# Projecting k and q of the cross blocks once, and making the rotated halves by copying

### What does this kernel compute?

```python
def rotate_half(x):
    x1, x2 = jnp.split(x, 2, axis=-1)
    return jnp.concatenate([-x2, x1], axis=-1)
q = proj(query, Wq, bq)          # y = x W^T + b, 16 heads of 8
k = proj(key, Wk, bk)
cos, sin = rope_tables(S, Hd)
q = q * cos + rotate_half(q) * sin
k = k * cos + rotate_half(k) * sin
attn = jnp.einsum('bhqd,bhkd->bhqk', q, k) * scale
```

### What does the change do?

A cross block's q and k are projected with one set of weights each; the second product, with the halves exchanged in the weights, is left out. For k, ScalarE copies the product with its bias to the first half of k_rope, SyncE starts two transfers that write it with its partition halves exchanged into the second half, and GpSimd multiplies both by the tables of cosines and sines before it adds them. For q, ScalarE makes the biased copy and two more copies of 64 partitions each, straight from the product to the other 64 partitions; VectorE then multiplies by the tables. The table of steps gains a task k_rope at -41, and k's later tasks move: k_hi from -45 to -39, k_mid from -43 to -37, k_stack from -37 to -34.

```diff
@@ -91,7 +91,7 @@
 
 LOCAL_AT = {"q": -49, "q_hi": -47, "q_mid": -44, "k_stack": -40, "q_stack": -40, "v": -20, "neg_max": -7, "nm_turn": -5, "o_even": 14,
             "o_odd": 18, "norm0": 20, "norm1": 22, "o_turn": 24, "proj": 26, "ln": 27, "y_turn": 29}
-CROSS_AT = {"k": -47, "k_hi": -45, "k_mid": -43, "k_stack": -37, "q": -34, "q_hi": -33, "q_mid": -32, "q_stack": -32, "v": -29,
+CROSS_AT = {"k": -47, "k_rope": -41, "k_hi": -39, "k_mid": -37, "k_stack": -34, "q": -34, "q_hi": -33, "q_mid": -32, "q_stack": -32, "v": -29,
             "neg_max": -7, "nm_turn": -6, "o_even": 13, "o_odd": 18, "norm0": 20, "norm1": 22, "o_turn": 24,
             "proj": 26, "ln": 28, "y_turn": 30, "route": 31, "gates": 33, "w_turn": 35}
 
@@ -275,6 +275,8 @@
         scr_written = [sem("q_scr"), sem("k_scr")]
         stacked = [[sem(f"{x}_stacked{i}") for i in range(NS)] for x in "qk"]
         half_stacked = [sem("q_half_stacked"), sem("k_half_stacked")]
+        k_swapped, k_turned = sem("k_swapped"), sem("k_turned")
+        q_biased, q_swapped = sem("q_biased"), sem("q_swapped")
         v_ready = sem("v_ready")
         s_scored, max_ready = sem("s_scored"), sem("max_ready")
         nm_ready, nm_turned = sem("nm_ready"), sem("nm_turned")
@@ -453,6 +455,13 @@
                         read_k(sp, 0, halves(0)[1])
                     if name == "q_mid" and j > 1:
                         write_q(sp, j)
+                    if name == "k":
+                        sp.wait_ge(roped[1], j - B + 1)
+                        if j > B:
+                            sp.wait_ge(full_ready[1], turn_of(1, j - 1) + 1)
+                        for half in range(2):
+                            sp.dma_start(rope[1][P // 2 * (1 - half):P // 2 * (2 - half), 1, :],
+                                         rope[1][P // 2 * half:P // 2 * (half + 1), 0, :]).then_inc(k_swapped, 16)
                     if name == "k_mid":
                         write_k(sp, j)
                     if name == "k_stack":
@@ -628,10 +637,10 @@
                         pairs = [(w_attn[:, 0, :], xT), (w_attn[:, 1, :], xT)]
                     elif name == "q":
                         pe.wait_ge(yT_ready, b + 1)
-                        pairs = [(w_cross[:, WQ, :], y1T), (w_cross[:, WQS, :], y1T)]
+                        pairs = [(w_cross[:, WQ, :], y1T)]
                     else:
                         pe.wait_ge(ld_cross, 64)
-                        pairs = [(w_cross[:, WK, :], ctxT), (w_cross[:, WKS, :], ctxT)]
+                        pairs = [(w_cross[:, WK, :], ctxT)]
                     for k, (w, src) in enumerate(pairs):
 
                         dst = ps_o[j][:, 0:S] if k and j < 2 else ps_a[:, k * S:(k + 1) * S]
@@ -828,19 +837,13 @@
                                   AX.X, ALU.max).then_inc(max_ready, 1)
 
             def rope_side(side, j):
-                b0 = (XQ, XK)[side]
-                if side == 1:
-                    dve.wait_ge(a_filled, a_turn("k", j) + 1)
-                else:
-                    dve.wait_ge(a_filled, a_turn("q", j) + 1)
-                if j > B:
-                    dve.wait_ge(full_ready[side], turn_of(side, j - 1) + 1)
+                dve.wait_ge(q_biased, j - B + 1)
                 if j == B:
                     dve.wait_ge(ld_cross, 64)
-                dve.scalar_tensor_tensor(rope[side][:, 0, :], ps_a[:, 0:S], bias[:, b0:b0 + 1], cos_t[:, :],
-                                         ALU.add, ALU.mult)
-                dve.scalar_tensor_tensor(rope[side][:, 1, :], ps_a[:, S:2 * S], bias[:, b0 + 1:b0 + 2], sin_t[:, :],
-                                         ALU.add, ALU.mult).then_inc(roped[side], 1)
+                dve.tensor_tensor(rope[side][:, 0, :], rope[side][:, 0, :], cos_t[:, :], ALU.mult)
+                dve.wait_ge(q_swapped, j - B + 1)
+                dve.tensor_tensor(rope[side][:, 1, :], rope[side][:, 1, :], sin_t[:, :],
+                                  ALU.mult).then_inc(roped[side], 1)
 
             def layer_norm_stats(src, st, mv, ve, tiles, ready):
                 for k in range(tiles):
@@ -855,8 +858,6 @@
                 b = j % B
                 if name == "q" and not is_local(j):
                     rope_side(0, j)
-                if name == "k":
-                    rope_side(1, j)
                 if name == "neg_max":
                     dve.wait_ge(max_ready, H * (j + 1))
                     if j >= 1:
@@ -1038,6 +1039,22 @@
                 if name == "q_hi":
                     for side in sides_with_q(j):
                         hi_part(side, j)
+                if name == "q" and not is_local(j):
+                    act.wait_ge(a_filled, a_turn("q", j) + 1)
+                    if j > B:
+                        act.wait_ge(full_ready[0], turn_of(0, j - 1) + 1)
+                    act.activation(rope[0][:, 0, :], ps_a[:, 0:S], ACT.Identity,
+                                   bias=bias[:, XQ:XQ + 1]).then_inc(q_biased, 1)
+                    for src, dst in ((slice(0, P // 2), slice(P // 2, P)), (slice(P // 2, P), slice(0, P // 2))):
+                        ins = act.activation(rope[0][dst, 1, :], ps_a[src, 0:S], ACT.Identity,
+                                             bias=bias[src, XQ:XQ + 1])
+                    ins.then_inc(q_swapped, 1)
+                if name == "k":
+                    act.wait_ge(a_filled, a_turn("k", j) + 1)
+                    if j > B:
+                        act.wait_ge(full_ready[1], turn_of(1, j - 1) + 1)
+                    act.activation(rope[1][:, 0, :], ps_a[:, 0:S], ACT.Identity,
+                                   bias=bias[:, XK:XK + 1]).then_inc(roped[1], 1)
                 if name == "k_hi":
                     hi_part(1, j)
                 if name == "q_mid":
@@ -1209,7 +1226,15 @@
                 b = j % B
                 if name == "q" and not is_local(j):
                     sum_rope(0, j)
-                if name == "k":
+                if name == "k_rope":
+                    pool.wait_ge(roped[1], j - B + 1)
+                    pool.wait_ge(k_swapped, 32 * (j - B + 1))
+                    if j == B:
+                        pool.wait_ge(ld_cross, 64)
+                    for i, table in enumerate((cos_t, sin_t)):
+                        ins = pool.tensor_tensor(rope[1][:, i, :], rope[1][:, i, :], table[:, :], ALU.mult)
+                    ins.then_inc(k_turned, 1)
+                    pool.wait_ge(k_turned, j - B + 1)
                     sum_rope(1, j)
                 if name == "q_hi":
                     for side in sides_with_q(j):
```

### What does the profiler show before the change?

One profiled execution on the slowest core, in us unless ns is written; L12 is line 12 of the kernel. 1 busy time (PEld: TensorE's weight loads), 2 busy tenths in 40 slices (PEclk: granted clock), 3 DMA queues, 4 the chain that ended last, 5 costly groups with the idle time before them and its releaser, 6 DMA issues.

```text
span 262.0 us, 6038 instructions
## 1 busy us (share of the span) xinstructions
PE 234.3 (89%) x2015; PEld 177.2 (68%) x2015; DVE 205.4 (78%) x533; ACT 150.1 (57%) x358; POOL 132.7 (51%) x220
## 2 busy tenths in 40 slices
PE   3797798999997998988998999999999999999991
PEld 1443555776674575754565557788879999899990
DVE  5868655678678688897799887886769979999982
ACT  2311165665674475765667557777575588477660
POOL 4518045345545465475648104354334756597791
PEclk9999799999999899997999799999999999999997
DMA  6377286350446443455250074422213333349600
GB/s 200 103 205 190 69 220 205 85 135 4 114 129 265 90 137 112 111 154 140 75 167 8 6 134 73 88 64 81 70 40 74 98 113 66 85 106 150 124 12 20
DMA packets 23607, 28.33 MB, mean 108 GB/s; under 512 B 2728, under 2 KB 20328, under 8 KB 22728
## 3 DMA queue, kind: packets, MB, share of 16 engines
q1 hardware_dynamic: 21784, 26.57, 39.9%
q10 hardware_dynamic: 1792, 1.38, 1.9%
HBM read 24.01 MB, written 3.74 MB: 106 GB/s over the span
## 4 chain that ended last, share of the span: by engine, by line
PE 56%; DVE 19%; DMA 7%; issue 7%; POOL 5%; ACT 3%; SPq 1%; POOLq 0%; ACTq 0%; DVEq 0%
PE ps_o L576 10%; PE ps_s L713 9%; PE ps_s L535 8%; DVE row_max L826 7%; PE ps_t L556 6%; PE ps_a L638 4%; POOL h_full L1267 4%; PE ps_s L529 3%; PE ps_a L742 3%; PE ps_e L661 3%; DMA q_stack<-scratch_parts 3%; DVE k_stack L957 2%; PE ps_t L713 2%; DMA scratch_parts<-probs 2%; PE ps_o L742 2%
## 5 line engine op out<-in xcount | busy, mean ns | idle before, releaser
L826 DVE TENSOR_REDUCE row_max<-ps_s 128x2 f32<-128x384 f32 (+1 forms) x128 | 75.8, 620 | 21.8 <-PE ps_s L535 18.9
L1014 ACT ACTIVATE probs<-ps_t 128x384 f32<-128x384 f32 (+1 forms) x128 | 67.6, 543 | 36.6 <-PE ps_t L556 36.1
L535 PE MATMUL ps_s<-k_stack,q_stack 72*128 72x192 bf16 (+1 forms) x256 | 47.1, 266 | 4.7 <-DVE row_max L826 3.8
L556 PE MATMUL ps_t<-q_stack,k_stack 75*128 75x192 bf16 (+1 forms) x256 | 46.4, 262 | 0.0
L1267 POOL TENSOR_TENSOR h_full<-q_stack,k_stack 128x256 f32<-128x256 f32 x35 | 29.6, 861 | 18.0 <-DVE q_stack L950 12.1
L535 PEld LDWEIGHTS ps_s<-k_stack,q_stack 72*128 72x128 bf16 x256 | 22.3, 100 | 21.6 <-DVE row_max L826 7.6
L576 PE MATMUL ps_o<-probs,v_ones 128*32 128x192 f32 (+1 forms) x512 | 32.4, 373 | 1.1 <-ACT probs L1014 1.1
L1256 POOL TENSOR_SCALAR_AFFINE_SELECT probs<-probs 128x128 f32<-128x128 f32 (+1 forms) x64 | 20.2, 350 | 25.8 <-ACT probs L1014 25.8
L1267 POOL TENSOR_TENSOR h_full<-q_stack 128x256 f32<-128x256 f32 x29 | 24.0, 838 | 17.5 <-DVE q_stack L950 9.1
L713 PE MATMUL ps_s<-y2T_hi,w_gu_hi 128*128 128x256 f32 x94 | 29.0, 309 | 1.1 <-issue 0.6
L556 PEld LDWEIGHTS ps_t<-q_stack,k_stack 75*128 75x128 bf16 x256 | 24.3, 99 | 6.6
(11 more groups left out here) (164 smaller groups left out, 517.0 us busy)
## 6 DMA issues: line engine op xcount, KB each, us to landing
k_stack<-scratch_w SPq DMA_DIRECT2D x35, 128.0 KB, 3.1
k_stack<-scratch_parts SPq DMA_DIRECT2D x21, 192.0 KB
q_stack<-scratch_w SPq DMA_DIRECT2D x29, 128.0 KB, 2.9
q_stack<-scratch_parts SPq DMA_DIRECT2D x8, 288.0 KB
w_gu<-w_gu_dram SPq DMA_DIRECT2D x9, 256.0 KB, 5.5
q_stack<-scratch_parts SPq DMA_DIRECT2D x3, 576.0 KB
scratch_parts<-k_parts SPq DMA_DIRECT2D x21, 64.0 KB
scratch_parts<-q_parts SPq DMA_DIRECT2D x6, 192.0 KB, 2.5
```

The lines of the kernel that those rows point to most:

```text
L535: last = pe.matmul(dst[:, k * width:(k + 1) * width], q_stack[j % NS][0:KS_ROWS, h, qt * P:(qt + 1) * P], k_stack[j % NS][0:KS_ROWS, h, k0 ...
L556: last = pe.matmul(dst[:, kt * width:(kt + 1) * width], k_stack[j % NS][0:KT_ROWS, h, kt * P:(kt + 1) * P], q_stack[j % NS][0:KT_ROWS, h, ...
L826: dve.tensor_reduce(row_max[j % 2][:, qt, 2 * pair:2 * pair + 2], ps_s[unit % 2][:, 0:2 * width].rearrange("p (k w) -> p k w", k=2), AX.X, ...
L1014: act.activation(probs[:, unit % PT_RING, 0:width], ps_t[unit % 2][:, 0:width], ACT.Exp, scale=SCALE).then_inc(exp_done, 1)
```

### How long did it take before?

| | before |
|---|---|
| median of 3 runs | 264.34 us (261.85 to 266.06) |
| profiled execution | 263.76 us |
| its span | 262.0 us |
| TensorE busy | 234.3 us (89%) |
| VectorE busy | 205.4 us (78%) |
| ScalarE busy | 150.1 us (57%) |
| GpSimd busy | 132.7 us (51%) |
| chain that ended last | TensorE 56%, VectorE 19%, DMA 7%, issue 7%, GpSimd 5%, ScalarE 3% |

### What happened to the run time?

Change in run time: +5.8%.

The changed kernel takes 278.43 us in the median of 4 executions (276.71 to 281.98); the kernel before took 263.1 us beside it (261.84 to 266.06). The ratio is 1.0578, with a 95% interval of 1.0464 to 1.0691: slower by 5.8%. A median is of all executions, while a ratio leaves out the slow ones of both kernels (some executions take over 1.5% longer than the fastest of their kernel), so a ratio is not the quotient of two medians. The profiled execution took 276.71 us with a span of 275.0 us.

The account below looks back on a forecast made before the run. TensorE was taken to set the pace, 56% of the chain of waits, with VectorE's row maxima between its products. 264.3 - 4.5 + 1 + 6 = 266.8 us, put at 266.0 for partial overlap; range 260.0 to 271.0.

Parts of the forecast that it names:

- The wait at k: Blocks 5 to 7: ScalarE waits at k_hi for the late k, exponentials and TensorE behind it; 2 us each, 6 us.
- The time of issue: SyncE issues k's exchange behind the read of the q stack, out from 93.23 to 95.30 us.
- the landing: Exchange of k lands near 98 us, by the 2.15 us of the write; GpSimd's passes bring k to 100 us.
- A part of the wait: Part of the waits overlaps TensorE's own work, so the sum of 266.8 us was put at 266.0 us.
- The 4.5 us to be saved by the shorter products: q and k projections on TensorE lose half their product in four blocks: 3.6 to 5.4 us saved, say 4.5.
- The path of q: From q's product to its sum, 1.9 us of copies and multiplication for 0.95; 0.3 us a block net, 1 us in all.
- The strongest way to the other side: Waits hide behind buffered exponentials and only the removed products count, giving 260 us.

Follow-up runs that it names:

- the q part alone: Changed kernel with k put back to two products, VectorE's two passes and its old steps; q still projected once with ScalarE's three copies: 267.46 us, 1.0156 of before.

### Why was the prediction wrong?

The forecast was 266.0 us (260 to 271), no change within 2%; the kernel takes 278.43 us. It named the cause, the exchange of k queued behind the read of q's stack, and mis-sized it; it also counted a gain that did not come.

**The main cause: the exchange of k is issued too late.** SyncE works through its program in order, and the two transfers stand behind the read of the previous block's q stack, which waits for a write. With only these transfers moved ahead of that read (0.50 us after the write of q's parts in the block looked at, for 4.58) the kernel takes 266.51 us, 12 us less, and 266.31 us with the transfers left out. With the k part alone, q made as before, it takes 277.92 us.

**The wait at k was put at 2 us for each of three blocks, 6 us; that term failed by its size.** ScalarE's wait for k_full, the rotated k that GpSimd sums, was put at some 2.5 us; in the three blocks it is 3.8, 5.4 and 4.8 us, 14.0 together. The time of issue was foreseen: 4.2 us after the write of q's parts by the forecast, 4.6 us in the second of these blocks. Too short was the landing: the estimate took the 2.15 us of q's write, which has no read issued just ahead of it, and from the issue of the exchange to GpSimd's start 4.9 us passed. Behind the read the transfers needed 4.0 us in the median, ahead of it 2.0 us. The Trainium skill, DMA: Bandwidth & Descriptors, section "Queues, rings and completion order", says that each of the DMA engines consumes a ring's descriptors in ring order; by that rule a small transfer would stand behind the large ones issued before it on the same queue, and the 4.0 and 2.0 us agree.

**A part of the wait was to overlap TensorE's work; little of it did.** Beside the 14.0 us of ScalarE's waits the stretch of the three blocks became 11.9 us longer, net of everything. Each engine works in order, so one late tile held the others one behind the other: ScalarE could not make the exponentials behind k_hi (TensorE idle 2.80 us at one stretch), and GpSimd could not make rstd, the scale of the LayerNorm (VectorE idle 4.12 us), so the next block's q came later as well. After such a stop the granted clock was 0.60 of full over the next 7.2 us, where it was 1.00 behind the same place in the kernel with the earlier exchange. Over the whole span its mean was 0.934 for 0.958 there, and the same 1999 products kept TensorE busy 236.6 us for 232.5; before, 2015 products took 234.3 us at 0.967.

**The 4.5 us to be saved by the shorter products did not come.** The products did shrink (k's from 4.2 to 2.5 us busy, q's from 6.0 to 3.9), but being in the chain of waits did not make them worth their length. The k part alone with the earlier exchange takes 1.0070 of before (1.0010 to 1.0131), and the q part alone 1.0156. With the transfers left out TensorE was busy 231.5 us for 234.3, 2.8 us less, while its waits for VectorE's row maxima rose as much, from 5.2 to 8.0 us. That the saved time went into these waits is likely, but no run shows it by itself; and for k, GpSimd's passes and a later read of q were not told apart.

**The path of q was put at 0.3 us longer for each block.** With the q part alone the time from the product's start to the sum grew by 2.3 us over four blocks, 0.6 us each. The two blocks whose product had taken over 1.9 us before grew by 0.1 and 0.2 us, the other two by 1.0 us each. The long products before had run at the lower level of the clock (0.50 of full, where the short ones had 1.00) and the halves that replaced them at full clock, so the 1.0 us is the price at one clock: ScalarE reaches the first copy 0.4 us after the product ends, where VectorE had been waiting for it. The sum also used q's shorter product twice, once in the 4.5 us and once in the 0.3 us. TensorE's waits for row maxima rose from 5.2 to 8.7 us with the q part alone.

**The strongest way to the other side, 260 us, did not happen:** even with no exchange to wait for, the time was 266.31 us.

### What carries over to other kernels?

A transfer that feeds an in-order chain is to be priced from where it stands in its issuer's program and behind which bytes, not from the landing time of another transfer elsewhere: here its place was worth 12 us of 278. When one late tile is awaited by several in-order engines, add up what each of them holds back, instead of setting the wait off against the work of the busiest one. A product that stands in the chain of waits is not worth its length unless what replaces it is ready as early; here, where copies replaced half of q's product, q's sum came 0.1 to 1.0 us later after the product's start.

### What was not expected of the hardware?

ScalarE's copies of 64 partitions to the other 64 took 0.47 us each, as long as a copy of all 128 partitions (0.48 us), so the exchange by halves costs two full copies. The same 64 KB transfer within the on-chip memory landed in 1.9 to 3.2 us ahead of the read of q's stack and in 3.4 to 5.7 us behind it. With q made as before it took 2.0 to 4.0 us ahead of the read (in an execution of 270.62 us), so its place before that read is not all that sets its landing.
